# Prologue of a graph-and-experts kernel: x loaded first, edges counted in pieces behind the tiles, the fill maximum through TensorE, the count matrix zeroed by GpSimd

### What does this kernel compute?

```python
def reference(x, src, dst, ...):                       # x (6250, 256); src, dst (200000,), dst sorted
    edge_index = jnp.stack([src, dst])
    # graph layer
    xt  = einsum('ni,oi->no', layernorm(x), W)
    out = segment_sum((xt + b)[src], dst)
    x   = x + out / (deg + 1)[:, None]
    # gated experts
    h = layernorm(x) @ W_gat                           # attention over ffn_edge_index (2, 131072)
    agg = softmax_per_destination(h, att_src, att_dst)
    w = top-2 gates of layernorm(agg), averaged over heads
    return x + sum_e w_e * (gelu(layernorm(x) @ W1[e] + b1[e]) @ W2[e] + b2[e])
```

### What does the change do?

- SyncE issues the load of the first batch of x straight after W, ahead of the edge lists.
- The packing and one-hots of the first edge list on VectorE become `count_edges(part)`, seven parts run behind tiles 0 to 6 instead of before tile 0. The scale of W (`row_scale`) is taken after the first batch's coefficients. The other pieces move to later tiles (42: `count_back`, 46: `unpack_edges`). On TensorE the counting runs after tile 8.
- The largest fill was found by GpSimd's partition_all_reduce and used by VectorE after the last tile; now TensorE turns the column after tile 44 and VectorE reduces it behind tile 45 (`most_back`).
- Half of C is zeroed by GpSimd, when the edge rows are stored and counted, not by VectorE after the last tile.
- GpSimd enters its loop once the table of passes is there (`idx_ready`) and fetches the first edge rows; its wait for `lo_stored` now stands in `keep`, the one for `ef_done` is gone.

```diff
--- before.py
+++ after.py
@@ -493,6 +493,7 @@
         def _(sp):
 
             sp.dma_start(W_sb[:, :, :], W.rearrange("(a p) i -> p a i", p=P)).then_inc(w_in, 16)
+            sp.dma_start(xb[:, 0, 0:BT, :], x_t[:, 0:BT, :]).then_inc(xb_in[0], 16)
             sp.wait_ge(pads_set, 2)
             for nat_t, e in ((dstn, dst), (srcn, src)):
                 rows_e = e[0:(EROWS - 1) * EPR].rearrange("(g e) -> g e", e=EPR)
@@ -510,7 +511,8 @@
                     sp.wait_ge(xs_ready, BT * (b_ - 2))
                 last_b = b_ == NT // BT - 1
                 full = BT - 1 if last_b else BT
-                sp.dma_start(xb[:, b_ % 3, 0:full, :], x_t[:, b_ * BT:b_ * BT + full, :]).then_inc(xb_in[b_ % 3], 16)
+                if b_ > 0:
+                    sp.dma_start(xb[:, b_ % 3, 0:full, :], x_t[:, b_ * BT:b_ * BT + full, :]).then_inc(xb_in[b_ % 3], 16)
                 if last_b:
                     sp.dma_start(xb[0:LAST, b_ % 3, BT - 1, :], x[(NT - 1) * P:N, :]).then_inc(xb_in[b_ % 3], 16)
                 if b_ == 1:
@@ -613,13 +615,15 @@
             nc.gpsimd.memset(X16[:, :, 2 * D:2 * D + 1], 1.0).then_inc(ones_set, 1)
             pool.wait_ge(wmax_ready, 1)
             nc.gpsimd.partition_all_reduce(wsc[:, 1:2], wsc[:, 0:1], P, RED.max).then_inc(wmax_ready, 1)
-            pool.wait_ge(fill_ready, 1)
-            nc.gpsimd.partition_all_reduce(fill[:, 1:2], fill[:, 0:1], P, RED.max).then_inc(fill_reduced, 1)
+            pool.wait_ge(etab_stored, 16 * P // GRAIN)
+            pool.wait_ge(hist_done, 1)
+            nc.gpsimd.memset(C[:, 1, :, :].rearrange("p a n -> p (a n)").bitcast(F32), 0.0).then_inc(C_clear, 1)
 
             keeps = Chain(pool, keep_steps)
 
             def keep(n):
 
+                pool.wait_ge(lo_stored, 32)
                 tile = pool.value_load(latch[0:1, 0:1], min_val=0, max_val=SPARE)
                 pool.wait_ge(xT_ready, n + 1)
                 at = AGh[:, ds(tile, 1), :].rearrange("p a n -> p (a n)")
@@ -638,9 +642,6 @@
                 pool.indirect_dma_start(eb[0:CK, :], None, etab, bass.IndirectOffsetOnAxis(ap=row_idx[:, 0:1], axis=0)).then_inc(erows_in, 16)
 
             pool.wait_ge(idx_ready, 1)
-            pool.wait_ge(etab_stored, 16 * P // GRAIN)
-            pool.wait_ge(ef_done, 2)
-            pool.wait_ge(lo_stored, 32)
             pool.sem_inc(eb_turned, 1)
             with pool.Fori(0, NT) as u:
                 q0 = steps_before(pool, u)
@@ -876,10 +877,11 @@
                     last = nc.tensor.transpose(PS[:, 7, (kin * 2 + a) * P:(kin * 2 + a + 1) * P], W_sb[:, a, kin * P:(kin + 1) * P], identf[:, :])
             last.then_inc(wt_turned, 1)
 
-            pe.wait_ge(hots_ready, 1)
-            for c in range(SPR):
-                last = nc.tensor.matmul(PS[0:CK, 6, 0:NT], hlo[0:EROWS, c, :], hhi[0:EROWS, c, :], start=(c == 0), stop=(c == SPR - 1))
-            nc.tensor.matmul(PS[0:CK, 6, NT:NT + 1], ones_col[0:EROWS, :], inv[0:EROWS, :], start=True, stop=True).then_inc(hist_done, 1)
+            def count_hots():
+                pe.wait_ge(hots_ready, 1)
+                for c in range(SPR):
+                    nc.tensor.matmul(PS[0:CK, 6, 0:NT], hlo[0:EROWS, c, :], hhi[0:EROWS, c, :], start=(c == 0), stop=(c == SPR - 1))
+                nc.tensor.matmul(PS[0:CK, 6, NT:NT + 1], ones_col[0:EROWS, :], inv[0:EROWS, :], start=True, stop=True).then_inc(hist_done, 1)
 
             def starts():
                 pe.wait_ge(cum_ready, 1)
@@ -898,6 +900,10 @@
                 nc.tensor.matmul(PS[0:1, 7, 0:NT], pcol[0:NT, :], identf[0:NT, 0:NT], start=True, stop=True)
                 nc.tensor.matmul(PS[0:1, 7, NT:2 * NT + 1], pcol[0:NT, :], tri[0:NT, 0:NT + 1], start=True, stop=True).then_inc(info_done, 1)
 
+            def turn_fill():
+                pe.wait_ge(fill_ready, 1)
+                nc.tensor.matmul(PS[0:1, 6, 0:P], fill[:, 0:1], identf[:, :], start=True, stop=True).then_inc(fill_reduced, 1)
+
             def turn_row(t):
                 pe.wait_ge(xs_ready, t + 1)
                 if t >= 2:
@@ -920,7 +926,7 @@
                 turn_row(t)
                 if t >= 1:
                     through_W(t - 1)
-                for at, do in ((BT, starts), (2 * BT, turn_counts), (3 * BT, sum_steps)):
+                for at, do in ((8, count_hots), (11, starts), (14, turn_counts), (17, sum_steps), (44, turn_fill)):
                     if t == at:
                         do()
             through_W(NT - 1)
@@ -1120,26 +1126,36 @@
             vec.tensor_reduce(wsc[:, 0:1], W_sb[:, :, :], AX.XY, ALU.max, apply_absolute_value=True).then_inc(wmax_ready, 1)
 
             nats = slice(0, EROWS)
-            v.wait_ge(iotas_ready, 1)
-            v.wait_ge(edges_loaded, 16 * 8)
-            link(vec.tensor_scalar(dstn[nats, :], dstn[nats, :], FAR, None, ALU.min),
-                 vec.tensor_scalar(srcn[nats, :], srcn[nats, :], N - 1, None, ALU.min))
             ends_at = dstn[nats, 0:EPR].rearrange("p (c g) -> p c g", g=GRAIN)[:, :, GRAIN - 1]
-            link(vec.tensor_tensor(turns_back[nats, :], dstn[nats, 0:EPR], dstn[nats, 1:EPR + 1], ALU.is_gt),
-                 vec.tensor_scalar(smp[nats, 0, :], ends_at, 7, None, ALU.arith_shift_right),
-                 vec.tensor_scalar(smp[nats, 1, :], ends_at, P - 1, None, ALU.bitwise_and))
-            link(vec.tensor_scalar(smp[nats, 1, :], smp[nats, 1, :], 1, None, ALU.arith_shift_right),
-                 vec.tensor_reduce(inv[nats, :], turns_back[nats, :], AX.X, ALU.max),
-                 vec.tensor_scalar(dstn[nats, :], dstn[nats, :], 13, None, ALU.logical_shift_left))
-            link(vec.tensor_tensor(srcn[nats, :], srcn[nats, :], dstn[nats, :], ALU.bitwise_or),
-                 vec.tensor_copy(smph[nats, :, :], smp[nats, :, :]))
-            link(vec.tensor_scalar(srcn[nats, :], srcn[nats, :], TAGGED, None, ALU.bitwise_or))
-            v.sem_inc(rows_packed, 1)
-            link(vec.tensor_tensor(hlo[nats, :, :], iota_lo[nats, 0:CK].unsqueeze(1).to_broadcast([EROWS, SPR, CK]),
-                                   smph[nats, 1, :].unsqueeze(2).to_broadcast([EROWS, SPR, CK]), ALU.is_equal),
-                 vec.tensor_tensor(hhi[nats, :, :], iota_lo[nats, 0:NT].unsqueeze(1).to_broadcast([EROWS, SPR, NT]),
-                                   smph[nats, 0, :].unsqueeze(2).to_broadcast([EROWS, SPR, NT]), ALU.is_equal))
-            v.sem_inc(hots_ready, 1)
+
+            def count_edges(part):
+
+                if part == 0:
+                    v.wait_ge(iotas_ready, 1)
+                    v.wait_ge(edges_loaded, 16 * 8)
+                    link(vec.tensor_scalar(dstn[nats, :], dstn[nats, :], FAR, None, ALU.min),
+                         vec.tensor_scalar(srcn[nats, :], srcn[nats, :], N - 1, None, ALU.min))
+                if part == 1:
+                    link(vec.tensor_tensor(turns_back[nats, :], dstn[nats, 0:EPR], dstn[nats, 1:EPR + 1], ALU.is_gt),
+                         vec.tensor_scalar(smp[nats, 0, :], ends_at, 7, None, ALU.arith_shift_right),
+                         vec.tensor_scalar(smp[nats, 1, :], ends_at, P - 1, None, ALU.bitwise_and))
+                if part == 2:
+                    link(vec.tensor_scalar(smp[nats, 1, :], smp[nats, 1, :], 1, None, ALU.arith_shift_right),
+                         vec.tensor_reduce(inv[nats, :], turns_back[nats, :], AX.X, ALU.max),
+                         vec.tensor_scalar(dstn[nats, :], dstn[nats, :], 13, None, ALU.logical_shift_left))
+                if part == 3:
+                    link(vec.tensor_tensor(srcn[nats, :], srcn[nats, :], dstn[nats, :], ALU.bitwise_or),
+                         vec.tensor_copy(smph[nats, :, :], smp[nats, :, :]))
+                if part == 4:
+                    link(vec.tensor_scalar(srcn[nats, :], srcn[nats, :], TAGGED, None, ALU.bitwise_or))
+                    v.sem_inc(rows_packed, 1)
+                if part == 5:
+                    link(vec.tensor_tensor(hlo[nats, :, :], iota_lo[nats, 0:CK].unsqueeze(1).to_broadcast([EROWS, SPR, CK]),
+                                           smph[nats, 1, :].unsqueeze(2).to_broadcast([EROWS, SPR, CK]), ALU.is_equal))
+                if part == 6:
+                    link(vec.tensor_tensor(hhi[nats, :, :], iota_lo[nats, 0:NT].unsqueeze(1).to_broadcast([EROWS, SPR, NT]),
+                                           smph[nats, 0, :].unsqueeze(2).to_broadcast([EROWS, SPR, NT]), ALU.is_equal))
+                    v.sem_inc(hots_ready, 1)
 
             def running_sums():
 
@@ -1184,11 +1200,12 @@
                 link(vec.tensor_scalar(info[0:1, IHALF:IHALF + 1], info[0:1, IHALF:IHALF + 1], 1, None, ALU.arith_shift_right))
                 v.sem_inc(idx_ready, 1)
 
-            v.wait_ge(wmax_ready, 2)
-            link(vec.tensor_scalar(wsc[:, 1:2], wsc[:, 1:2], 1e-25, None, ALU.max))
-            link(vec.reciprocal(wsc[:, 2:3], wsc[:, 1:2]), vec.tensor_scalar(wsc[:, 3:4], wsc[:, 1:2], 1.0 / 64.0, None, ALU.mult))
```

(55 more changed lines are left out.)

### Where does the old version spend its time?

How to read it: one execution, slowest core, us unless ns; L and a number is a source line. 1 busy time by engine, 2 the same in 40 slices (tenths; PEclk the granted TensorE clock), 3 DMA queues, 4 the chain that set the end, 5 groups by cost and what they waited for, 6 DMA issues and landing times. The chain is left out here.

```text
span 2784.9 us, 78113 instructions
## 1 busy us (share of the span) xinstructions
PE 2448.6 (88%) x26176; PEld 2077.0 (75%) x26176; DVE 2234.3 (80%) x7576; ACT 1659.6 (60%) x2310; POOL 1054.3 (38%) x1388
## 2 busy tenths in 40 slices
PE   4669999999999993888888888888888759999999
PEld 3459999999999992777777777777777636666666
DVE  6858888888888874989989999999899875556556
ACT  2534444444444443777877777777777645555554
POOL 0012222222222213777777777777777400000000
PEclk9879999999999996999999999999999979999999
DMA  5400000000000005212221122122211120000000
GB/s 146 135 10 24 24 24 24 24 24 24 24 24 24 24 24 131 36 32 36 36 32 36 32 36 36 32 36 36 32 36 33 20 68 15 15 8 15 14 8 17
DMA packets 112471, 97.62 MB, mean 35 GB/s; under 512 B 41851, under 2 KB 96027, under 8 KB 112315
## 3 DMA queue, kind: packets, MB, share of 16 engines
q1 hardware_dynamic: 83675, 85.14, 10.4%
q0 software_dynamic: 28768, 12.15, 4.8%
HBM read 79.84 MB, written 23.76 MB: 37 GB/s over the span
## 5 line engine op out<-in xcount | busy, mean ns | idle before, releaser
L685 POOL DMA_INDIRECT rows<-att_table,istage x848 | 840.1, 991 | 283.2 <-issue 280.1
L1027 PE MATMUL PS<-M,S 128*128 128x260 f16 x6784 | 789.7, 276 | 161.7 <-DVE M L1559 161.7
L1027 PEld LDWEIGHTS PS<-M,S 128*128 128x128 f16 x6784 | 656.6, 98 | 275.9 <-issue 169.9
L746 ACT CAST C<-PS 128x392 f16<-128x392 f32 x800 | 401.9, 502 | 464.2 <-PE PS L951 464.2
L959 PE MATMUL PS<-XR,C 128*128 128x257 f16 x2499 | 604.4, 278 | 0.0
L960 PE MATMUL PS<-XR,C 128*128 128x256 f16 x2499 | 591.0, 272 | 0.0
L798 ACT ACTIVATE ST<-lob,minus_node 128x1024 f16<-128x1024 f16 x432 | 460.0, 1135 | 4.1 <-DMA lob<-lo_rows 4.1
L951 PE MATMUL PS<-OHC,Sl 128*128 128x98 f16 x3200 | 420.2, 266 | 2.2 <-DVE OHC L1340 2.2
L803 ACT ACTIVATE ST<-ST 128x4096 f16<-128x4096 f16 x108 | 390.7, 3617 | 0.1
L1338 DVE TENSOR_TENSOR Sl<-iota_four,low 128x512 f16<-128x512 f16 x800 | 336.8, 421 | 31.4 <-DVE xnb L1387 11.4
L951 PEld LDWEIGHTS PS<-OHC,Sl 128*128 128x128 f16 x3200 | 312.1, 115 | 13.6 <-issue 2.5
(11 more groups left out here) (309 smaller groups left out, 2422.2 us busy)
## 6 DMA issues: line engine op xcount, KB each, us to landing
lob<-lo_rows SPq DMA_DIRECT2D x108, 256.0 KB, 3.2
rows<-att_table,istage POOLq DMA_INDIRECT x848
xin<-x_pad SPq DMA_DIRECT2D x50, 128.0 KB, 2.1
x_next<-xnew SPq DMA_DIRECT2D x50, 128.0 KB, 1.7
XR<-x_next SPq DMA_DIRECT2D x7, 896.0 KB, 11.2
x_pad<-in_x_dram SPq DMA_DIRECT2D x1, 6250.0 KB
out_dram<-XR SPq DMA_DIRECT2D x12, 512.0 KB
W_see<-in_L_ffn_W_dram SPq DMA_DIRECT2D x100, 56.0 KB, 1.9
```

The source lines that it names most:

```text
L685: pool.indirect_dma_start(rows[:, h, k, :], None, atable, bass.IndirectOffsetOnAxis(ap=istage[:, h * BC + k:h * BC + k + 1], axis=0)).then ...
L746: nc.scalar.copy(C[:, h, :, k * CPS * WN:(k + 1) * CPS * WN].rearrange("p a (w r) -> p w a r", r=WN), PS[:, k % 2, 0:CPS * KW].rearrange(" ...
L1027: last = nc.tensor.matmul(PS[:, j, 0:HIV], S[:, h, r, j * P:(j + 1) * P], M[:, h, r, part * HIV:(part + 1) * HIV], start=False, stop=False ...
```

### How fast was the old version?

| | |
|---|---|
| time, median of 3 | 2784.06 us |
| profiled execution, its own time | 2786.91 us |
| its span | 2784.9 us |
| granted TensorE clock, mean | 0.964 of full |
| busy, TensorE matmul (PE) | 2448.6 us (88%) |
| busy, VectorE (DVE) | 2234.3 us (80%) |
| busy, ScalarE (ACT) | 1659.6 us (60%) |
| busy, GpSimd (POOL) | 1054.3 us (38%) |

### What was predicted before the run?

The prediction took the first 171 us to be bound by a serial order, inside the tiles mostly by VectorE. Gains of 19 us up to the last low part and 15 us behind it gave 2784 - 34 = 2750 us, range 2739 to 2763.

### What happened to the run time?

The kernel now needs 0.64% less time.

The changed kernel takes 2768.60 us (median of 4, 2764.79 to 2768.73) against 2785.78 us for the kernel before (4 runs); the ratio is 0.9936, 95% interval 0.9919 to 0.9953. It is faster, by 17 us. The forecast was 2750 us with a range of 2739 to 2763. The direction was right, the gain half of what was forecast, and the time lies above the range.

What follows compares the result with a forecast made beforehand.

Steps and rivals of the forecast that it cites:

- The early start: Ahead of tile 0: with x loaded first, the first low part comes at about 17.5 us, 24.5 us earlier.
- The filling of the idle time: Inside the tiles: the moved edge work fills 12 of 18 us of VectorE's idle time; the stretch becomes about 112.5 us.
- The tail: Behind the last tile: 4.0 us of clearing and pair count go, and 15.98 us of waiting less 5: 15 us.
- Clearing C falls into GpSimd's idle time: In the first 171 us: GpSimd clears C while otherwise idle; no size of its own was given.
- The front: From the start to the last low part, which was to come near 130 us, 19 us earlier.

### Why was the prediction half right?

The changed kernel takes 2768.6 us; 2750 us was forecast. That is above its range of 2739 to 2763: half of the forecast gain of 34 us came. The forecast had four steps.

**The early start: right.** It said that with x loaded first the first low part would come at 17.5 us instead of 42.03, held by the scale that GpSimd delivers at 16 us. It came at 18.00 us; the scale came at 16.7, and VectorE had waited 5.75 us for it. The edge lists were there in time.

**The filling of the idle time: wrong, and this is the miss.** It said that the 17.1 us of edge work, put between the tiles, would fill 12 of the 18 us in which VectorE waited for ScalarE there, so that the tiles would take 112.5 us instead of 106.5 and the last low part come at 130 us. The tiles took 131.6 us and the last low part came at 149.6 us. VectorE's busy time grew by 18.7 us, near the 18.1 that the forecast had put there, but its time without work did not fall; it grew from 23.0 to 29.4 us. The forecast took the old waits to be idle time that any work could fill, and did not look at what the new order does to TensorE. The change also moves the places where TensorE waits for a result of VectorE (the hops): three in the tiles before, four after. Before, TensorE came to a hop five or six tiles behind the piece it needs (pieces at 1, 9 and 16, hops at 7, 14 and 21). Now it comes one to two tiles behind (pieces at 6, 10, 13 and 16, hops at 8, 11, 14 and 17). TensorE runs some tiles ahead of VectorE, so it arrives before the piece is done and stands: 3.8, 9.8, 2.7 and 3.9 us. Its later tiles stand behind the hop, the tiles in flight run out, and VectorE waits for a new one to pass through four steps on two engines: 18.7 us of its 24.1 us of waits follow these four places.

The Trainium skill says in "TensorE: Matmul & The Clock Gate", section "The mechanism", that matmuls start and end in the order of the program. The trace agrees: the tile's matmuls at L912 and L920 come only after the 9.79 us wait at L890.

This was tested. With only the hops moved apart (five tiles between piece and hop) the kernel took 2752.84 us, 14.1 us less than the changed kernel on the same chip. Its tiles took 113.0 us, against the 112.5 us of the forecast, its last low part came at 130.4 us, and VectorE's waits for ScalarE fell from 24.1 to 4.8 us. So the edge work did fit into idle time, as much of it as forecast, once the hops stood far enough behind their pieces.

**The tail: right in mechanism, too small.** It said 15 us: 4.0 us of clearing and pair count, and 16 us of waiting for the first edge rows less 5 us for the engines' own entry. From the start of the last low part to the first edge rows the time fell from 22.3 to 3.6 us, 18.7 us. The 5 us left for entry were too many: TensorE entered within 1.35 us, and VectorE within 2.77 us, about 1 us of which shows before the first build. With GpSimd's early entry alone, everything else as before, the kernel took 2771.80 us, 12.8 us less. Its tail was 14.7 us shorter, where the forecast had 11; the other 4.0 us of the 18.7 are the clearing and the pair count, as forecast.

**Clearing C falls into GpSimd's idle time: right for GpSimd, but it put the cost for VectorE at nothing.** The clearing takes 2.71 us while GpSimd has nothing else to do. But one copy of VectorE, 64x2 fp32 in the running sums, fell under it in three profiled executions. There it took 2.17, 1.59 and 1.70 us and ended within 0.02 us of the clearing; in the other three, where it did not, it took 0.15 or 0.16 us. That is 1.4 to 2.0 us of VectorE's time, in the changed kernel within the piece for which TensorE stood 9.8 us. What it cost the kernel's time was not measured apart; the kernel with the hops moved apart has it too.

The main cause of the measured gain is therefore GpSimd's entry into its loop and its first fetch, which left the path behind the last tile: 12.8 us of the 17.7 us alone. With the clearing and the fill moved too, and the front as it was, the kernel took 2763.84 us, 20.8 us less than before, all of the gain or more. Of the 8.0 us between these two kernels the clearing and the pair count explain 4.0; the rest is open. The front, which was to bring 19 us, brought nothing: 24.0 us won ahead of tile 0 and 25.1 us lost inside the tiles. The main cause of that loss is the hops that came too close behind their pieces: moving them apart alone gave 14.1 us back.

What stays open: with the hops apart GpSimd's first gather of the attention stage starts at 1054.6 us instead of 1091.4, 36.8 us earlier than before, but the profiled execution is only 31.2 us shorter. Some 5 us are given back in the attention stage (1114.3 us from the first gather to the last, 1109.1 before), which no edit touches. It took 1112.6 us in the kernel with the front put back, and 1108.9 to 1109.8 us in the other three profiled executions. It was not tried why. Nor was it measured apart from the waits what the lower clock in the tiles (0.73 against 0.83 with the hops apart) cost; it may be a part of what the waits took. Without any edit in the tiles the stretch scattered by 1.9 us between two executions of the changed kernel (131.6 us at 0.73, 129.7 at 0.78), and by 4.1 us between the kernel before and the same kernel with GpSimd's early entry (106.5 at 0.81, 102.4 at 0.85). Against that the hops moved apart took 16.7 to 18.6 us off it.

### What carries over to other kernels?

Idle time of an engine inside a pipeline is only free for new work if the engines that feed it do not have to wait for that work. Before moving a piece between tiles, count, at each place where another engine picks up its result, how many tiles lie between the piece and the pick-up, and compare it with the number of tiles in flight (four buffers of products here): with too few, an engine that takes its work in order stops the whole pipeline. One or two tiles cost waits of 2.7 to 9.8 us here, five left at most 0.2 us at the same four places; what lies between was not tried. And an engine's first pass into a loop can cost more than the work in it; let it enter as soon as its first inputs are there, and put the waits that only its later steps need at those steps.

### What did the runs show of the hardware?

GpSimd's first pass into its loop is slow and was so in each kernel that was profiled: 7.51 us before, 7.77 us after, 10.59 us with the hops apart, between two small instructions that in the second pass lie 0.77 us apart. With the front put back it was 10.05 us. VectorE and TensorE entered the same loop in 2.77 and 1.35 us. What the 7.5 us are spent on no run shows; the profile says only "issue".

Work on GpSimd can hold VectorE up. While GpSimd cleared 128x3136 words (2.71 us), VectorE's fp32 copy of 64x2 elements waited for its end in each of the three executions where it fell under it (2.17, 1.59 and 1.70 us instead of 0.15). Not every instruction did: under the same clearing, copies of 64x1 took their usual 0.14 us.

TensorE's clock in the prologue differs from one execution to the next of the same kernel. The two profiled executions of the changed kernel had 0.73 and 0.78 granted over the tile stretch, and their first edge rows were turned at 153.23 and 150.82 us. After the 9.79 us wait the four matmuls of a tile took 1.91 us; late in the prologue of the kernel before, with tiles following closely, they took 1.03 us:

```profile
142.26 1.03 PE L914 MATMUL PS<-WT,Sl 128*128 128x256 f32 x4
```

The clock granted in the 2.2 us from 60.40 us, right behind that wait, was 0.50, which is the lower of the two levels, 1.2 GHz; from 142.04 to 143.20 us of the kernel before it was 1.00, which is 2.4 GHz. The Trainium skill tells of these two levels, the lower one after idle time ("TensorE: Matmul & The Clock Gate", section "What's actually happening"); the trace agrees with 1.91 and 1.03 us for the same four matmuls. The kernel before has such stretches too, without a hop: behind a wait of 3.08 us for ScalarE its four matmuls at 128.62 us took 1.91 us. So a hop that drains the pipeline costs once in the wait, and may cost again in the slower tiles behind it.
